# Normed-key cross attention: the first 1,024 probabilities of a row turned by VectorE in 32x32 blocks and carried across partitions by DMA

### What does this kernel compute?

```python
xn = layer_norm(x, g_norm)
q = xn @ Wq
k, v = jnp.split(context @ Wkv, 2, axis=-1)
q, k, v = map(split_heads, (q, k, v))            # (4, 16, n, 64)
k = jnp.concatenate([nk, k], axis=2)             # null key ahead
v = jnp.concatenate([nv, v], axis=2)
q = l2norm(q) * q_scale
k = l2norm(k) * k_scale
sim = jnp.einsum('bhid,bhjd->bhij', q, k) * 8.0
attn = jax.nn.softmax(sim.astype(jnp.float32), axis=-1)
out = jnp.einsum('bhij,bhjd->bhid', attn, v)
out = out.transpose(0, 2, 1, 3).reshape(b, -1, 1024) @ Wout
return layer_norm(out, g_out)
```

### What was edited?

Tiles 0 to 7 of each head (keys 0 to 1023) are no longer turned by PE. VectorE writes them in transposed 32x32 blocks to a new tile `crossed`, reading every fourth key, so that the partitions of one block of 32 queries hold keys 4j+b. Four DMA transfers a unit, one for each block of 32 queries, 256 KB each in runs of 2 KB, carry them to the tile `moved` with keys on the partitions. Tiles 8 to 12 are turned by PE as before. The product with V of unit n now stands in the step of unit n+1, ahead of `s2`, and takes tiles 8 to 12 first. The slots of the key and value making are spread anew over 27 places, the last ones of a unit now behind `s2`, `max2`, `exp2`, `factor` and `lower`. The loads of the context go into the same list as the transfers.

```diff
-    TURNS = [((0, 8), ...), ((1, 8), ...), ((0, 12), (1, 12)),
-             ((0, 0), (0, 1), (0, 2), (0, 3)), ((0, 4), (0, 5), (0, 6), (0, 7)),
-             ((1, 0), (1, 1), (1, 2), (1, 3)), ((1, 4), (1, 5), (1, 6), (1, 7))]
-    TURN_BY_DVE = (False, True, False, True, True, False, True)
+    TURNS = [((0, 8), (0, 9), (0, 10), (0, 11)), ((1, 8), (1, 9), (1, 10), (1, 11)), ((0, 12), (1, 12))]
+    TURN_BY_DVE = (False, True, False)
+    FC = CUT // P
+    SLOTS = 7
...
+    K_AT, V_AT, KT_AT = (0, 1, 2, 4, 5, 7, 8, 9), (10, 12, 14, 15, 18, 21, 25), (16, 17, 19, 20, 22, 23, 24, 26)
...
-        if ahead:
-            plan.append(("s2", n + 1, 0))
-        if 0 <= n < N:
-            plan.append(("pv", n, 0))
-        if ahead:
-            plan += [(kind, n + 1, h) for h in range(2) for kind in ("max2", "exp2", "factor", "lower")]
-        if 0 <= n < N:
-            plan.append(("take", n, 0))
+            if t == 2:
+                if 0 <= n < N:
+                    plan += [("cross", n, 0), ("cross", n, 1), ("move", n, 0)]
+                if 0 <= n - 1 < N:
+                    plan.append(("pv", n - 1, 0))
+                if ahead:
+                    plan.append(("s2", n + 1, 0))
+                    plan += [(kind, n + 1, h) for h in range(2) for kind in ("max2", "exp2", "factor", "lower")]
+                if 0 <= n - 1 < N:
+                    plan.append(("take", n - 1, 0))
...
+                elif kind == "move":
+                    sp.wait_ge(cross_done.sem, cross_done.nth(2 * n + 2))
+                    if n >= 2:
+                        wait_made(sp, ("pv", n - 2, 0))
+                    for g in range(4):
+                        sp.dma_start(moved[:, n % 2, g].rearrange("k h c j -> k (h c j)"),
+                                     crossed[32 * g:32 * g + 32, n % 2].rearrange("i b h c j -> i b (h c j)")).then_inc(landed[n % 2].sem, 16)
...
-                    for c in range(KC):
+                    order = list(range(FC, KC)) + list(range(FC))
+                    for c in order:
+                        if c == 0:
+                            pe.wait_ge(landed[n % 2].sem, landed[n % 2].nth(64, n // 2))
                         for h in range(2):
+                            src = probsT[0:high(c), n % 2, h, c - FC, :] if c >= FC else moved[:, n % 2, :, h, c, :]
...
+                elif kind == "cross":
+                    dve.wait_ge(lowered[i].sem, lowered[i].nth(n + 1))
+                    if n >= 2:
+                        dve.wait_ge(landed[n % 2].sem, landed[n % 2].nth(0, n // 2))
+                    dve.transpose(crossed[:, n % 2, :, i, :, :].rearrange("p b c j -> p c b j"),
+                                  probs[:, n % 2, i, 0:CUT].rearrange("p (c j b) -> p c b j", b=4, j=32)).then_inc(cross_done.sem, 1)
```

More of the change, by code:

```diff
@@ L2535, in wide_attention @@
     KU = (KC + 1) // 2
-    TURNS = [((0, 8), (0, 9), (0, 10), (0, 11)), ((1, 8), (1, 9), (1, 10), (1, 11)), ((0, 12), (1, 12)),
-             ((0, 0), (0, 1), (0, 2), (0, 3)), ((0, 4), (0, 5), (0, 6), (0, 7)),
-             ((1, 0), (1, 1), (1, 2), (1, 3)), ((1, 4), (1, 5), (1, 6), (1, 7))]
-    TURN_BY_DVE = (False, True, False, True, True, False, True)
+    TURNS = [((0, 8), (0, 9), (0, 10), (0, 11)), ((1, 8), (1, 9), (1, 10), (1, 11)), ((0, 12), (1, 12))]
+    TURN_BY_DVE = (False, True, False)
+    FC = CUT // P
+    SLOTS = 7
     slots = {}
@@ L2547, in put @@
         for e in events:
-            slots.setdefault(len(TURNS) * step + slot, []).append(e)
+            slots.setdefault(SLOTS * step + slot, []).append(e)
+    K_AT, V_AT, KT_AT = (0, 1, 2, 4, 5, 7, 8, 9), (10, 12, 14, 15, 18, 21, 25), (16, 17, 19, 20, 22, 23, 24, 26)
     for s in range(NS):
@@ L2553, in wide_attention @@
         for i, e in enumerate(making):
-            put(a, i, e)
-            put(a, i + 2, ("sum",) + e[1:] if e[0] == "k" else ("sum", s, 7))
-        put(a + 1, 3, ("root", s, 0))
+            put(a, K_AT[i], e)
+            put(a, K_AT[i] + 2, ("sum",) + e[1:] if e[0] == "k" else ("sum", s, 7))
+        put(a, 12, ("root", s, 0))
         for u in range(KU):
-            put(a + 1, u + 1, ("v", s, u))
+            put(a, V_AT[u], ("v", s, u))
         for u in range(8):
-            put(a + 1, 3 + u, ("scale", s, u))
+            put(a, 12 + u, ("scale", s, u))
         for u in range(8):
-            put(a + 2, 1 + u, ("kt", s, u) if u < KU else ("qt", s, 0))
+            put(a, KT_AT[u], ("kt", s, u) if u < KU else ("qt", s, 0))
+        if s % 4 == 3 and s // 4 + 2 < B:
+            put(a, V_AT[-1], ("load", s // 4 + 2, 0))
         put(a + 10, 6, ("invert", s, 0))
@@ L2571, in wide_attention @@
             plan += [("s1", n + 1, 0), ("max1", n + 1, 0)]
-        for t in range(len(TURNS)):
+        for t in range(SLOTS):
             if t == 0:
-                plan += slots.get(len(TURNS) * n, [])
-            if 0 <= n < N:
+                plan += slots.get(SLOTS * n, [])
+            if 0 <= n < N and t < len(TURNS):
                 plan.append(("turn", n, t))
             if t:
-                plan += slots.get(len(TURNS) * n + t, [])
+                plan += slots.get(SLOTS * n + t, [])
             if ahead:
                 plan += {0: [("exp1", n + 1, 0)], 1: [("max1", n + 1, 1)], 2: [("exp1", n + 1, 1)]}.get(t, [])
-        if ahead:
-            plan.append(("s2", n + 1, 0))
-        if 0 <= n < N:
-            plan.append(("pv", n, 0))
-        if ahead:
-            plan += [(kind, n + 1, h) for h in range(2) for kind in ("max2", "exp2", "factor", "lower")]
-        if 0 <= n < N:
-            plan.append(("take", n, 0))
+            if t == 2:
[8 more added lines that the diff above has]
+                    plan.append(("take", n - 1, 0))
     RING = 4
@@ L2616, in wide_attention @@
         probs = place.sbuf("probs", [P, 2, 2, K])
-        probsT = place.sbuf("probsT", [P, 2, 2, KC, P])
+        probsT = place.sbuf("probsT", [P, 2, 2, KC - FC, P])
+        crossed = place.sbuf("crossed", [P, 2, 4, 2, FC, 32])
+        moved = place.sbuf("moved", [P, 2, 4, 2, FC, 32])
         sums = place.sbuf("sums", [P, 2, 2, 8])
@@ L2633, in wide_attention @@
         lowered = [place.counter(f"lowered{h}") for h in range(2)]
+        cross_done = place.counter("cross_done")
+        landed = [place.counter(f"landed{i}", per=64) for i in range(2)]
         made = [place.counter(f"made{i}") for i in range(RING)]
@@ L2675, in take_turn @@
             if t == 2:
-                to = probsT[0:LAST, n % 2, :, KC - 1, :]
+                to = probsT[0:LAST, n % 2, :, KC - 1 - FC, :]
                 src = bank[0:LAST, 0:2 * P].rearrange("p (c q) -> p c q", q=P)
@@ L2679, in take_turn @@
                 h, c = parts[0]
-                to, src = probsT[:, n % 2, h, c:c + 4, :], bank[:, :].rearrange("p (c q) -> p c q", q=P)
+                to, src = probsT[:, n % 2, h, c - FC:c - FC + 4, :], bank[:, :].rearrange("p (c q) -> p c q", q=P)
             return to, src, taken
@@ L2694, in _ @@
         def _(sp):
-            for b in range(2, B):
-                wait_made(sp, ("v", 4 * (b - 2) + 3, KU - 1))
-                sp.dma_start(source[:, b % 2, 0:S], m.dram["ctx_T"][b]).then_inc(source_in[b % 2].sem, 16)
+            for kind, n, i in plan:
+                if kind == "load":
+                    wait_made(sp, ("v", 4 * (n - 2) + 3, KU - 1))
+                    sp.dma_start(source[:, n % 2, 0:S], m.dram["ctx_T"][n]).then_inc(source_in[n % 2].sem, 16)
+                elif kind == "move":
[5 more added lines that the diff above has]
+                                     crossed[32 * g:32 * g + 32, n % 2].rearrange("i b h c j -> i b (h c j)")).then_inc(landed[n % 2].sem, 16)
         @block.tensor
@@ L2724, in _ @@
                     for h in sorted({h for h, c in TURNS[i]}):
[L2725 to L2728, removed]
+                        pe.wait_ge(exp_done[h].sem, exp_done[h].nth(2 * n + 2))
                     for j, (h, c) in enumerate(TURNS[i]):
@@ L2737, in _ @@
                     bank, full_up = empty(pe, e)
-                    wait_taken(pe, ("turn", n, 5))
-                    wait_taken(pe, ("turn", n, 6))
-                    for c in range(KC):
+                    wait_taken(pe, ("turn", n, 1))
+                    wait_taken(pe, ("turn", n, 2))
+                    order = list(range(FC, KC)) + list(range(FC))
+                    for c in order:
+                        if c == 0:
+                            pe.wait_ge(landed[n % 2].sem, landed[n % 2].nth(64, n // 2))
                         for h in range(2):
+                            src = probsT[0:high(c), n % 2, h, c - FC, :] if c >= FC else moved[:, n % 2, :, h, c, :]
                             mm = pe.matmul(bank[64 * h:64 * h + 64, 0:P], V[0:high(c), s % 2, c, 128 * pair + 64 * h:128 * pair + 64 * h + 64],
-                                           probsT[0:high(c), n % 2, h, c, :], start=(c == 0), stop=(c == KC - 1), skip_group_check=True)
```

(3 more changed lines are left out.)

### Where does the old version spend its time?

How to read it: one execution, slowest core, us unless ns; L and a number is a source line. 1 busy time by engine, 2 the same in 40 slices (tenths; PEclk the granted TensorE clock), 3 DMA queues, 4 the chain that set the end, 5 groups by cost and what they waited for, 6 DMA issues and landing times. The chain is left out here.

```text
span 3844.3 us, 92143 instructions
## 1 busy us (share of the span) xinstructions
PE 3233.3 (84%) x38454; PEld 2276.1 (59%) x38454; DVE 2605.9 (68%) x4523; ACT 1955.7 (51%) x3506; POOL 1270.5 (33%) x836
## 2 busy tenths in 40 slices
PE   7575898999999997756559668999999987999996
PEld 4455656777777776631123345666666665667674
DVE  5424485666666666369977777888888874677773
ACT  1331344555555554359961234566566553445553
POOL 1102204555555552410021236565655541000000
PEclk9786798999999999788868889999999998889998
DMA  1023301000000000820000211121221101000000
GB/s 41 5 72 95 118 1 40 10 1 1 10 1 1 1 1 8 251 73 1 1 5 1 64 60 42 48 56 32 55 55 34 36 22 45 10 20 20 12 2 12
DMA packets 88710, 131.15 MB, mean 34 GB/s; under 512 B 18450, under 2 KB 60106, under 8 KB 87532
## 3 DMA queue, kind: packets, MB, share of 16 engines
q1 hardware_dynamic: 85292, 119.03, 11.1%
q0 software_dynamic: 3008, 6.23, 0.4%
HBM read 86.63 MB, written 10.94 MB: 25 GB/s over the span
## 5 line engine op out<-in xcount | busy, mean ns | idle before, releaser
L2875 POOL TENSOR_TENSOR wide_probs<-wide_probs,wide_factor 128x1024 f32<-128x1024 f32 x128 | 239.6, 1893 | 311.0 <-ACT wide_factor L2836 311.0
L2832 ACT ACTIVATE wide_probs<-wide_ps_s,wide_nm 128x1024 f32<-128x1024 f32 (+1 forms) x256 | 237.2, 927 | 172.2 <-DVE wide_nm L2917 152.4
L2383 ACT ACTIVATE narrow_probsT<-narrow_ps 128x512 f32<-128x512 f32 (+1 forms) x448 | 220.1, 582 | 136.2 <-PE narrow_ps L2287 133.8
L2912 DVE TENSOR_REDUCE wide_nm<-wide_ps_s 128x1 f32<-128x1024 f32 x128 | 156.0, 1219 | 193.6 <-PE wide_ps_s L2718 193.6
L4024 POOL TENSOR_TENSOR local_turn<-local_turn 128x1024 f32<-128x1024 f32 x96 | 226.6, 2367 | 162.2 <-DVE local_turn L4082 161.6
L2437 DVE TENSOR_REDUCE narrow_part<-narrow_ps 128x1 f32<-128x512 f32 x384 | 242.5, 685 | 50.9 <-PE narrow_ps L2270 48.4
L3231 DVE TENSOR_TENSOR bonds_strain<-peri_in_moved 128x1568 f32<-128x1568 f32 (+15 forms) x128 | 250.4, 2042 | 0.7 <-PEq L66 0.7
L2270 PE MATMUL narrow_ps<-second_KQ 32*128 32x512 f32 x768 | 247.1, 668 | 1.1 <-ACT second_KQ L2354 1.0
L2730 PE MATMUL wide_ps<-model_ident,wide_probs 128*128 128x128 f32 (+1 forms) x1664 | 238.9, 274 | 10.8 <-DVE wide_probsT L2922 9.1
L3285 PE MATMUL bonds_ps<-bonds_act_of,bonds_out 128*32 128x400 f32 (+15 forms) x1024 | 139.5, 671 | 112.8 <-ACT bonds_act_of L3253 112.7
L2922 DVE COPY wide_probsT<-wide_ps 128x512 f32<-128x512 f32 x256 | 173.8, 687 | 85.0 <-PE wide_ps L2730 84.3
(11 more groups left out here) (652 smaller groups left out, 8196.1 us busy)
## 6 DMA issues: line engine op xcount, KB each, us to landing
moe_w<-in_L_ffn_w SPq DMA_DIRECT2D x62, 512.0 KB, 4.6
local_V<-local_V SPq DMA_DIRECT2D x96, 128.0 KB
e_wqkv<-in_L_ffn_qkv SPq DMA_DIRECT2D x6, 1536.0 KB, 6.9
local_V<-local_V SPq DMA_DIRECT2D x144, 64.0 KB
context_rows<-in_ctx SPq DMA_DIRECT2D x8, 768.0 KB
e_keys<-in_ctx_T SPq DMA_DIRECT2D x6, 800.5 KB, 5.2
e_source<-in_ctx_T SPq DMA_DIRECT2D x4, 800.5 KB, 4.5
second_source<-in_ctx_T SPq DMA_DIRECT2D x4, 800.5 KB, 6.0
```

The costliest lines, as they stand in the source:

```text
L2383: act.activation(probsT[0:high, c % PROBS, h, 0:wide], bank[0:high, 0:wide], ACT.Exp).then_inc(t_taken_act.sem, 1)
L2832: act.activation(probs[:, n % 2, h, lo:hi], ps_s[h][:, 0:hi - lo], ACT.Exp, bias=nm[:, n % 2, h, 2 * half:2 * half + 1], scale=1.0, accum_ ...
L2875: pool.tensor_tensor(v, v, factor[:, n // 4 % 2, j:j + 1].broadcast_to([P, CUT]), ALU.mult).then_inc(lowered[i].sem, 1)
```

### How fast was the old version?

| | before |
|---|---|
| median of 3 runs | 3840.72 us (3835.41 to 3852.32) |
| the profiled execution's own time | 3846.09 us |
| its span | 3844.3 us |
| PE, DVE, ACT, POOL busy over the span | 84%, 68%, 51%, 33% |
| first and last PE transpose of probabilities, from the span's start | 632.0 and 1511.0 us |
| the same transposes: number, median | 1664, 273 ns |
| busy in 735 to 1175 us: PE, DVE, ACT, POOL | 424.76, 279.16, 256.10, 236.47 us |

### What was expected?

PE was taken to bound the attention; 2.3 us of transposes less 0.9 us of idleness saved 1.4 us a unit, 90 us over 64 units: 3840.7 - 90 + 6 = 3757 us, 8 times in 10 between 3705 and 3835.

### What happened to the run time?

New time over old: 1.0102, so slower.

The changed kernel takes 3886.72 us (median, 3879.9 to 3891.83) against 3847.45 us for the kernel before in the same runs: ratio 1.0102, 95% interval 1.0075 to 1.013, so 39 us slower. The profiled execution has a span of 3878.6 us.

A forecast was written before the change was run, and what follows sets the result against it.

The forecast's parts named there:

- 90 us saved over 64 units: Attention units: 2.3 us of PE transposes removed less 0.9 us of new PE idleness saves 1.4 us a unit.
- PE bounds the attention, and it loses 2.3 us of transposes a unit: Attention on PE: busy 424.76 of 440 us; 16 of 26 transposes go at 0.142 us each, 2.3 us a unit.
- VectorE gains two transposes at 1.22 us and stays near 9 us a unit: VectorE, each unit: loses three copies of 0.69 us, gains two 1,024-element block transposes priced at 1.22 us.
- its other side: VectorE ahead of `max2`: transposes of some 3 us each need 13 us, pitch 14.5 us, 3885 us; slower by over 0.5%: 0.12.
- The chain from `s2` over its maxima and exponentials to the next `s1` is 4.1 us, and the work put behind `s2` fills it on PE but for 0.9 us: PE behind `s2`: 4.1 us chain, filled by `s2` (1.3 us) and late-slot work (mean 1.9 us), leaving about 0.9 us idle.
- PE runs at the full clock: PE in the attention: its 424.76 of 440 us busy were taken at the full clock.
- The transfers land in time; 6 us are given back at the end: Transfers: 1 MB a unit, some 10 us to land, no wait; the last product's wait at the end costs about 6 us.

### Why was the prediction wrong?

The forecast was 3757 us, 90 us saved over 64 units and 6 us given back at the end; measured was 39 us slower. The main cause is that the 32x32 block transposes on VectorE take 2.02 us each and not 1.22 us, and that their 4 us a unit stand ahead of the second maximum (of keys 1024 and up), which the next unit's scores wait for in their turn. With adjacent reads alone, which bring a transpose to 1.22 us, a unit took 13.68 us instead of 14.44 us: 0.76 us a unit, 48 us of the kernel. Two costs that the forecast did not have add to it, a late copy out of PSUM and a late row sum. With all three repaired a unit took 12.80 us, 1.64 us less than in the changed kernel, 103 us over 63 units, where 123 us lie between the forecast (84 us faster) and the result (39 us slower). Below, `s1` and `s2` are PE's scores of keys 0 to 1023 and of the other 578.

- *PE bounds the attention, and it loses 2.3 us of transposes a unit.* True before: PE was busy 424.76 of 440 us. After, it is busy 367.92 us, so the removed work was no longer what the time depends on. The size was high as well: PE busy a unit fell from 13.5 us (424.76/440 of a pitch of 14.00) to 11.8 us (406.41/440 of 12.80, in the kernel with the reads adjacent, the copy of the product ahead of the exponentials and the row sums behind the second maximum), 1.7 us. Part of this lies in the counting: the busy times of PE's groups overlap at their borders (in 735 to 1175 us before they add up to 492.2 us where PE was busy 424.76), so a group's busy time divided by its number, 0.142 us a transpose, is more than its removal frees. The rest is open.
- *VectorE gains two transposes at 1.22 us and stays near 9 us a unit.* This step failed. The row used as a price reads adjacent elements; the transpose reads every fourth. VectorE is busy 11.3 us a unit (344.16/440 of 14.44). The forecast had named this as its other side, at 3 us a transpose and a time of 3885 us; the price that was measured is 2 us, and the rest of that time came from elsewhere, so that this figure lies next to the measured time is chance. The Trainium skill bears on it (SBUF — State Buffer, "Door 1: The DMA port swizzle (why `[64,N]` ≈ `[32,N]`)"): SBUF has lines of 16 bytes, and an access that goes on to a new line pays for it. With that rule every one of these reads pays and the adjacent ones mostly don't; 2.01 against 1.22 us agrees. The same note puts the free stride at 4 float32; at exactly that stride the read was not free here, and the measurement decides.
- *The chain from `s2` over its maxima and exponentials to the next `s1` is 4.1 us, and the work put behind `s2` fills it on PE but for 0.9 us.* The chain was right: the shortest such stretches took 4.2 to 4.3 us, before and after. The filling was wrong. I counted PE's work behind `s2` and not the four PSUM banks it needs. The fourth user waited for the V product's bank, which ScalarE emptied behind both exponentials; PE waited for this 63.2 us between 735 and 1511 us, and the work ended up behind the chain. With the copy alone moved to right behind the product, the stretch fell from 5.67 to 5.06 us, and the kernel came level with the one before (1.0009): 0.51 us a unit, 32 us.
- *Left out: what the new order of the key and value making makes wait.* The row sums of squares of the keys, moved to new places, stood ahead of the next first maximum and behind GpSimd's corrections, 3.8 us in one unit of four. Moved behind the second maximum, on top of the other two repairs, they gave 0.33 us a unit, 21 us. The kernel before had the same pair of instructions and a wait of 0.3 us.
- *PE runs at the full clock.* Nearly: the mean of 735 to 1175 us was 0.98. In the fourth unit of a step of four, the stretch from `s2` to `s1` was at a granted clock of 0.77 to 0.83 in 9 of 15 cases, at 1.2 us each, some 10 us in all. With adjacent reads alone, and with the early copy alone, this was so in one of 15. So about 10 us of the 48 us, and of the 32 us, above came by way of the clock.
- *The transfers land in time; 6 us are given back at the end.* The transfers came out right: 1 MB a unit landed without a wait but for the last product, which waited 6.6 us; they took 4.7 us in the median. The end as a whole cost 12 us and not 6: behind the wait, the last 32 products with carried probabilities took 3.68 us, where 32 such products took 1.92 us earlier; the granted clock was 0.66 from 1560 to 1571 us.

The mechanism as such holds: with adjacent reads, the early copy and the later sums together, a unit takes 12.80 us, 1.20 us less than before (forecast: 1.4 us), and the kernel is 1.7% faster than the one before (0.983, 0.9776 to 0.9885). Adjacent reads there pair probabilities with V rows of other keys, so this shows the cost of the read, and that kernel computes another result. That V's rows could be laid out to match, and the right result had at this speed, was not tried.

### What carries over to other kernels?

Price a moved operation by its own access pattern, not by a row of the same size: a strided read alone made it 1.65 times as long. When work is moved to fill a wait, list what that work needs besides the engine, here one of four PSUM banks, and who frees it and when in that engine's order. And when an engine that was 97% busy is relieved, go through the other engines' in-order queues and ask what stands ahead of the next link of the chain.

### What did the runs show of the hardware?

The granted clock was 1.00 in all of 735 to 1175 us before and 0.98 after. Windows of two like stretches from `s2` to `s1` of the kernel after, and last the same with adjacent reads (length; PE, PEld, DVE, ACT, POOL busy; clock, DMA share, GB/s):

```profile
1252.03:1259.65 7.62, 5.14 (x31) 3.94 (x29) 4.80 (x7) 2.52 (x9) 3.74 (x2) 0.83 0.54 114
1194.95:1201.35 6.40, 3.92 (x30) 2.79 (x29) 4.76 (x7) 2.52 (x9) 2.66 (x2) 1.00 0.49 84
```

```profile
1272.60:1278.71 6.11, 3.96 (x30) 2.84 (x29) 3.33 (x7) 2.52 (x9) 2.65 (x2) 1.00 0.68 143
```

A clock of 1.00 is the upper of the two levels (2.4 GHz); a mean of 0.83 means that a part of the stretch ran at the lower one (1.2 GHz). About the same matmuls take 1.2 us more of PE where the granted clock dropped, and PE idled 2.48 us in both stretches of the kernel after. Of its 13 stretches of this kind between 730 and 1430 us, 8 took 7.6 to 7.7 us, all at a clock of 0.78 to 0.83, and the other five 6.4 to 6.8 us, all at 1.00; that is some 10 us. With the copy moved ahead the same stretch took 5.4 us in nearly every step, and with adjacent reads 6.1 us. What makes the clock drop in the one and not in the other stays open.

A copy of 128x512 float32 within SBUF on VectorE (the spread of the inverse sums) took 427 ns before in all 16 cases and 1692 ns in the median after, and the floor under the squared norms went from 196 to 1154 ns. In the new order both meet GpSimd's corrections of 1,024 elements: the copy that began at 1243.40 us ran to 1244.60 us while GpSimd was busy from 1242.39 to 1246.35 us. The Trainium skill (SBUF — State Buffer, "Who interferes with whom") says that VectorE copies and tensor-scalar operations can enter a mode that uses a port pair shared with GpSimd, and that whoever comes second is blocked for the whole instruction; these durations agree. The block transposes didn't lengthen that way: with adjacent reads they stayed between 1200 and 1236 ns in all 128 cases, and GpSimd was busy beside more than half of them.
